# Low halves of the gate and up weights: two DMAs on negated rounded weights instead of GpSimd subtractions

**Profiler page.** One profiled execution on the slowest core, in us unless ns is written; L12 is line 12 of the kernel. 1 busy time (PEld: TensorE's weight loads), 2 busy tenths in 40 slices (PEclk: granted clock), 3 DMA queues, 4 the chain that ended last, 5 costly groups with the idle time before them and its releaser, 6 DMA issues.

```text
span 81.4 us, 1266 instructions; the slowest of 8 cores (79.1 to 81.7 us)
## 1 busy us (share of the span) xinstructions
PE 67.4 (83%) x334; PEld 52.0 (64%) x334; DVE 52.7 (65%) x122; ACT 32.9 (40%) x61; POOL 26.3 (32%) x40
## 2 busy tenths in 40 slices
PE   3979999999999639795893299999999969899900
PEld 1244868898677227682580299999998846556600
DVE  0002298846239999999998889479973796833320
ACT  0603596661899994990023373222352200000000
POOL 4200000006923233999999999100000000000000
PEclk9999999999999999999999855599999999999997
DMA  0799979999600000000000000000000000000020
GB/s 0 137 253 197 211 208 272 299 299 326 258 22 4 0 0 0 0 0 4 0 0 0 0 0 0 8 0 0 0 4 0 0 0 0 0 8 0 0 78 15
DMA packets 1820, 5.29 MB, mean 65 GB/s; under 512 B 336, under 2 KB 976, under 8 KB 1424
## 3 DMA queue, kind: packets, MB, share of 16 engines
q1 hardware_dynamic: 1376, 4.89, 22.2%
q10 hardware_dynamic: 432, 0.26, 1.5%
HBM read 5.02 MB, written 0.13 MB: 63 GB/s over the span
## 4 chain that ended last, share of the span: by engine, by line
PE 56%; DVE 18%; issue 11%; DMA 5%; ACT 5%; DVEq 1%; ACTq 0%
PE bank L318 56%; DMA x_sb<-x 5%; DVE work L1060 2%; DVE work L1194 2%; DVE work L928 2%; DVE v_base L986 2%; DVE hz L1069 2%; DVE bound L923 1%; DVE bound L912 1%; ACT v_exp L672 1%; ACT v_one L679 1%; DVE uC L1048 1%; ACT v_exp L677 1%; ACT normed L681 1%; DVE seg L929 1%
## 5 line engine op out<-in xcount | busy, mean ns | idle before, releaser
L318 PE MATMUL bank<-work,w_down 128*128 128x256 f32 x36 | 9.9, 400 | 0.9 <-DVE work L1194 0.9
L761 ACT ACTIVATE work<-bank 128x512 f32<-128x512 f32 x9 | 5.4, 599 | 10.2 <-PE bank L318 10.2
L1194 DVE TENSOR_TENSOR work<-work,bank 128x512 f32<-128x512 f32 x8 | 5.4, 688 | 3.8 <-PE bank L318 3.8
L318 PEld LDWEIGHTS bank<-work,w_down 128*128 128x128 f32 x36 | 6.1, 189 | 2.6 <-issue 1.5
L318 PE MATMUL bank<-warm 128*128 128x512 bf16 x18 | 6.6, 488 | 1.4 <-DVE warm L1004 1.4
L872 POOL TENSOR_TENSOR w_gate_lo<-w_gate,w_gate_hi 128x384 fp32r<-128x384 f32 x6 | 6.8, 1130 | 0.0
L1189 DVE TENSOR_TENSOR work<-work,bank 128x512 f32<-128x512 f32 x9 | 6.2, 684 | 0.9 <-PE bank L318 0.9
L872 POOL TENSOR_TENSOR w_up_lo<-w_up,w_up_hi 128x384 fp32r<-128x384 f32 x6 | 6.2, 1038 | 0.0
L837 POOL TENSOR_SCALAR scale<-mod 128x1 f32<-128x1 f32 x1 | 0.2, 237 | 15.6 <-ACT mod L711 15.6
L318 PE MATMUL bank<-x_sb,center 128*128 128x256 f32 x6 | 2.7, 582 | 2.8 <-ACT w_skip L726 2.2
L318 PE MATMUL bank<-h_hi,w_gate_hi 128*128 128x256 f32 x18 | 4.7, 351 | 0.0
(11 more groups left out here) (194 smaller groups left out, 162.9 us busy)
## 6 DMA issues: line engine op xcount, KB each, us to landing
w_gate<-w_gate_in SPq DMA_DIRECT2D x1, 1152.0 KB, 9.6
w_up<-w_up_in SPq DMA_DIRECT2D x1, 1152.0 KB, 12.6
w_down<-w_down_in SPq DMA_DIRECT2D x1, 1152.0 KB, 15.2
lates<-lates_in SPq DMA_DIRECT2D x1, 272.0 KB, 6.2
setup<-setup_in SPq DMA_DIRECT2D x1, 263.0 KB, 5.1
w_mod<-w_mod_in SPq DMA_DIRECT2D x1, 256.0 KB, 5.9
projs<-projs_in SPq DMA_DIRECT2D x1, 144.0 KB, 5.6
x_sb<-x ACTq DMA_DIRECT2D x1, 128.0 KB, 4.1
```

The source lines that it names most:

```text
L318: return nc.tensor.matmul(out, lhsT, rhs, start=start, stop=stop)
L761: A(sg[:, q % SG_RING], ps_g[q % 2][:], ACT.Silu).then_inc(sg_ready, 1)
L1194: V.tensor_mul(act_o[:, q], act_o[:, q], ps_comb[q % 2][:]).then_inc(weighed_ready, 1)
```

**Starting point.**

| | before |
|---|---|
| median of 3 runs | 85.11 us (84.58 to 85.31) |
| profiled execution, its time | 85.26 us |
| its span, slowest core | 81.7 us (all cores 79.1 to 81.7) |
| PE busy | 67.4 us (83%) x334 |
| DVE busy | 52.7 us (65%) x122 |
| ACT busy | 32.9 us (40%) x61 |
| POOL busy | 26.3 us (32%) x40 |
| mean granted TensorE clock, slowest core | 0.951 |

**Computes.**

```python
x = x + ga * mamba(layernorm(x) * (1 + ca) + sa)          # x: 2048 tokens x 128
h = layernorm(x) * (1 + cb) + sb
topk, tw = route(h, router_w, bias)                       # 4 of 16 experts
combine = (one_hot(topk, E) * tw[..., None]).sum(1)
g = einsum('td,edf->etf', h, gate_w)                      # 16 experts, 128 x 128 each
u = einsum('td,edf->etf', h, up_w)
y = einsum('etf,efd->etd', silu(g) * u, down_w)
routed = einsum('etd,te->td', y, combine)
shared = silu(h @ sh_gate_w) * (h @ sh_up_w) @ sh_down_w  # two more units of 128
out = x + gb * (routed + shared)
```

**Modification.** ScalarE rounds the weights with the sign reversed, `minus = round(-w)`. GpSimd issues four DMAs that copy `minus` into the low tile, each after its piece was rounded, and then four DMAs that add the full weights to it in place, each after its copy has landed: `lo = minus + w`. The activations are negated in the same manner, so that minus times minus gives the sum its sign: `minus_hi = round(-h)`, `h2_hi = round(h)`, `minus_lo = -h - minus_hi`. TensorE waits for the whole first nine units of gate (then of up) instead of for three units of each, and takes its operands in a changed order. There are twelve GpSimd instructions less and one VectorE instruction more.

```diff
 # gate_up (TensorE)
-                            pe.wait_ge(lo_ready, 2 * ((unit(q) + 1) // LOW_PIECE) + k + 1)
-                        for part in (w_hi, w_lo):
-                            for i in range(2):
-                                mm(target[...], part[k][:, unit(q) + i], h2_hi[:], ...)
+                            pe.wait_ge(minus_ready, 2 * (unit(q) // 9) + k + 1)
+                            pe.wait_ge(lo_ready[2 * ((unit(q) + 1) // 9) + k], 16)
+                        for i in range(2):
+                            mm(target[...], w_minus[k][:, unit(q) + i], minus_hi[:], ...)
                         if q == 0 and k == 0:
-                            pe.wait_ge(mid_dve.sem, mid_dve.done("h_lo", t))
+                            pe.wait_ge(mid_dve.sem, mid_dve.done("h_hi", t))
                         for i in range(2):
-                            last = mm(target[...], w_hi[k][:, unit(q) + i], h2_lo[:], ...)
+                            mm(target[...], w_lo[k][:, unit(q) + i], h2_hi[:], ...)
+                        if q == 0 and k == 0:
+                            pe.wait_ge(mid_dve.sem, mid_dve.done("minus_lo", t))
+                        for i in range(2):
+                            last = mm(target[...], w_minus[k][:, unit(q) + i], minus_lo[:], ...)
 # ScalarE
-                    nc.scalar.copy(w_hi[k][:, units], (w_gate, w_up)[k][:, units]).then_inc(hi_ready, 1)
+                    nc.scalar.activation(w_minus[k][:, units], (w_gate, w_up)[k][:, units], ACT.Copy, scale=-1.0).then_inc(minus_ready, 1)
-                    A(h2[:], xs[:], ACT.Identity, bias=sb_).then_inc(md.step("h"), 1)
+                    A(h2[:], xs[:], ACT.Identity, bias=sb_, scale=-1.0).then_inc(md.step("h"), 1)
 # GpSimd; SPLITS = [(0, slice(0, 9)), (1, slice(0, 9)), (0, slice(9, 18)), (1, slice(9, 18))]
                 def low_weights():
-                    for piece in range(PIECES):
-                        units = slice(piece * LOW_PIECE, (piece + 1) * LOW_PIECE)
-                        for k in range(2):
-                            pool.wait_ge(hi_ready, 2 * (piece * LOW_PIECE // 9) + k + 1)
-                            G.tensor_sub(w_lo[k][:, units], (w_gate, w_up)[k][:, units], w_hi[k][:, units]).then_inc(lo_ready, 1)
+                    for n, (k, units) in enumerate(SPLITS):
+                        pool.wait_ge(minus_ready, n + 1)
+                        G.dma_start(w_lo[k][:, units], w_minus[k][:, units]).then_inc(lo_copied[n], 16)
+                    for n, (k, units) in enumerate(SPLITS):
+                        pool.wait_ge(lo_copied[n], 16)
+                        G.dma_start(w_lo[k][:, units], (w_gate, w_up)[k][:, units], accum_op=ALU.add).then_inc(lo_ready[n], 16)
 # VectorE, tail
-                    V.scalar_tensor_tensor(xs[:], ps_xc2, one_cb, sq2[:], ALU.mult, ALU.mult).then_inc(mid_dve.step("xs"), 1)
+                    V.scalar_tensor_tensor(xs[:], ps_xc2, minus_cb, sq2[:], ALU.mult, ALU.mult).then_inc(mid_dve.step("xs"), 1)
                     m_wait("xs")
-                    V.tensor_scalar(h2_hi[:], xs[:], sb_, None, ALU.add).then_inc(mid_dve.step("h_hi"), 1)
-                    m_wait("h_hi")
-                    V.scalar_tensor_tensor(h2_lo[:], xs[:], sb_, h2_hi[:], ALU.add, ALU.subtract).then_inc(mid_dve.step("h_lo"), 1)
+                    V.tensor_scalar(minus_hi[:], xs[:], sb_, None, ALU.subtract).then_inc(mid_dve.step("minus_hi"), 1)
+                    V.tensor_scalar(h2_hi[:], xs[:], -1.0, sb_, ALU.mult, ALU.add).then_inc(mid_dve.step("h_hi"), 1)
+                    m_wait("minus_hi")
+                    V.scalar_tensor_tensor(minus_lo[:], xs[:], sb_, minus_hi[:], ALU.subtract, ALU.subtract).then_inc(mid_dve.step("minus_lo"), 1)
```

More of the change, by code:

```diff
@@ L60 @@
              "zC", "d_far", "d_near", "scan0", "scan1", "hz0", "hz1"]
-FRONT_POOL = ["ones", "eps", "minus_one", "ident0", "ident", "center0", "center", "combs", "one_cb", "sign0", "sign", "size0", "size", "gates",
+FRONT_POOL = ["ones", "eps", "minus_one", "ident0", "ident", "center0", "center", "combs", "minus_cb", "sign0", "sign", "size0", "size", "gates",
               "scaled0", "scaled1", "uz", "A_neg", "zuC", "t_direct", "p0", "p1", "t_one0", "t_one1"]
@@ L64 @@
 MID_ACT = ["sq", "lnv", "rstd", "h", "x2", "explog"]
-MID_DVE = ["xs", "h_hi", "h_lo", "combine", "cT_hi", "cT"]
+MID_DVE = ["xs", "minus_hi", "h_hi", "minus_lo", "combine", "cT_hi", "cT"]
 ROUTER_STEPS = 24
@@ L144, in build_program @@
         sb_, cb_ = mod[:, 1:2], mod[:, 2:3]
-        one_cb, ga_bounded, gb_bounded = (scale[:, k:k + 1] for k in range(3))
+        minus_cb, ga_bounded, gb_bounded = (scale[:, k:k + 1] for k in range(3))
         warm = sb("warm", [P, 1], BF16)
@@ L190, in build_program @@
         xs, sq2, h2 = sb("xs", [P, OWN]), sb("sq2", [P, OWN]), sb("h2", [P, OWN])
-        h2_hi, h2_lo = sb("h2_hi", [P, OWN], F32R), sb("h2_lo", [P, OWN], F32R)
+        h2_hi, minus_hi, minus_lo = (sb(k, [P, OWN], F32R) for k in ("h2_hi", "minus_hi", "minus_lo"))
         x2, out_sb = sb("x2", [P, OWN]), sb("out_sb", [P, OWN])
-        w_hi = [sb("w_gate_hi", [P, UNITS, P], F32R), sb("w_up_hi", [P, UNITS, P], F32R)]
+        w_minus = [sb("w_gate_minus", [P, UNITS, P], F32R), sb("w_up_minus", [P, UNITS, P], F32R)]
         w_lo = [sb("w_gate_lo", [P, UNITS, P], F32R), sb("w_up_lo", [P, UNITS, P], F32R)]
@@ L226, in build_program @@
             for engine, names in (("pe", FRONT_PE), ("act", FRONT_ACT), ("dve", FRONT_DVE), ("pool", FRONT_POOL)))
-        hi_ready, lo_ready = sem("hi_ready"), sem("lo_ready")
+        minus_ready, lo_ready = sem("minus_ready"), [sem(f"lo_ready{n}") for n in range(4)]
+        lo_copied = [sem(f"lo_copied{n}") for n in range(4)]
         yg_ready = sem("yg_ready")
@@ L489, in gate_up @@
                         if t == 0:
-                            pe.wait_ge(lo_ready, 2 * ((unit(q) + 1) // LOW_PIECE) + k + 1)
-                        for part in (w_hi, w_lo):
-                            for i in range(2):
-                                mm(target[:, i * OWN:(i + 1) * OWN], part[k][:, unit(q) + i], h2_hi[:],
-                                   start=part is w_hi and i == 0, stop=False)
+                            pe.wait_ge(minus_ready, 2 * (unit(q) // 9) + k + 1)
+                            pe.wait_ge(lo_ready[2 * ((unit(q) + 1) // 9) + k], 16)
+                        for i in range(2):
+                            mm(target[:, i * OWN:(i + 1) * OWN], w_minus[k][:, unit(q) + i], minus_hi[:], start=i == 0, stop=False)
                         if q == 0 and k == 0:
-                            pe.wait_ge(mid_dve.sem, mid_dve.done("h_lo", t))
+                            pe.wait_ge(mid_dve.sem, mid_dve.done("h_hi", t))
                         for i in range(2):
-                            last = mm(target[:, i * OWN:(i + 1) * OWN], w_hi[k][:, unit(q) + i], h2_lo[:], start=False, stop=i == 1)
+                            mm(target[:, i * OWN:(i + 1) * OWN], w_lo[k][:, unit(q) + i], h2_hi[:], start=False, stop=False)
+                        if q == 0 and k == 0:
+                            pe.wait_ge(mid_dve.sem, mid_dve.done("minus_lo", t))
+                        for i in range(2):
+                            last = mm(target[:, i * OWN:(i + 1) * OWN], w_minus[k][:, unit(q) + i], minus_lo[:], start=False, stop=i == 1)
                         last.then_inc(done, 1)
@@ L541, in tail @@
                     last.then_inc(mid_pe.step("logits"), 1)
-                    pe.wait_ge(mid_dve.sem, mid_dve.done("h_hi", t))
+                    pe.wait_ge(mid_dve.sem, mid_dve.done("minus_hi", t))
                     for q in range(8):
@@ L836, in gates @@
                     act_wait("mods")
-                    G.tensor_scalar(one_cb, cb_, 1.0, None, ALU.add).then_inc(front_pool.step("one_cb"), 1)
+                    G.tensor_scalar(minus_cb, cb_, -1.0, 1.0, ALU.mult, ALU.subtract).then_inc(front_pool.step("minus_cb"), 1)
                     G.tensor_scalar(sign, gate, 0.0, 2.0, ALU.is_ge, ALU.mult).then_inc(front_pool.step("sign0"), 1)
```

**Effect.** The edit cost 3.6% of the run time.

| | before | after |
|---|---|---|
| median | 85.11 us (84.28 to 87.90, 5 runs) | 89.04 us (87.69 to 94.21, 5 runs) |
| ratio | 1 | 1.0355, 95% interval 1.0246 to 1.0465 |
| PE busy, core 7 | 67.4 us | 67.4 us |
| DVE busy, core 7 | 52.7 us | 48.0 us |
| POOL busy, core 7 | 26.3 us | 19.6 us |

The account below looks back on a forecast made before the run. The prediction took TensorE to set the pace, delayed by the first low-half additions queued behind four copies. Its sum was 85.1 + 4.2 (late first up part) + 0.5 (clock) = 89.8 us, range 85.9 to 97.0 us.

Parts of the forecast that it names:

- TensorE paces the kernel from the first gate product on: Feed-forward matmuls: TensorE sets the pace, running without a real gap for almost 20 us; first up part 4.2 us late.
- About 2 us to the first byte: Start of the GpSimd-issued copies: an estimated 2 us from the earliest issue at 38.73 us until data moves.
- 1.4 us for each copy: Low-half copies of 576 KB: each takes some 1.4 us of the transfer engines, judged from three 1152 KB loads.
- the end of four copies: Copies issued ahead of the first addition: 38.7 + 2 + 5.6 = 46.3 us.
- An addition costs twice a copy: Adding DMAs: 2.8 us each plus 1 us to report; first gate part near 50.1 us, first up part near 52.9.
- `xs`, the VectorE step that opens the feed-forward part, up to 1.4 us sooner: VectorE check steps ahead of `xs`: without GpSimd subtractions beside them, `xs` may start up to 1.4 us sooner.
- Half a microsecond for a longer stretch at low clock: TensorE's clock: drops further during the longer idle stretch, adding 0.5 us to the time.
- The later pieces arrive in time: Low-half pieces after the first gate and up parts: wanted only after four pairs, so no further wait.
- The total, 85.1 + 4.2 + 0.5: Whole kernel: time before, late first up part and clock allowance sum to 89.8 us.
- The strongest case for the other side: Low-half transfers: additions overlap copies at load speed, first parts by 46 us, 83.7 us; faster by over 1% given 0.12.

**Why the prediction was right, and the step that missed.**

The forecast was 89.8 us; the median measured was 89.04 us, and 88.1 us by the ratio (1.0355 times 85.11). The main cause is TensorE's wait for the low halves of the weights: it stood idle for 4.79 us ahead of the first gate product and for 1.35 us ahead of the first up product, each time until an adding DMA had landed. Before the change the first gate product had waited for no weights. With the low tile not read and all eight transfers left in, the first gate product started 4.9 us sooner and the output step came 8.2 us sooner; the lowest time was 78.86 us against 87.48 us. With only the signs reversed and GpSimd computing the low halves, the kernel took 84.86 us beside 85.24 us for the kernel before. All times of single steps below are from core 7 and counted from a GpSimd product that lies ahead of the change in both kernels. Step by step:

- TensorE paces the kernel from the first gate product on, and what lies on the path is the two first additions. This held: after the up product it had no wait for a later piece of weights. The first up product came 4.19 us later than before; 4.2 us was forecast.
- About 2 us to the first byte, 1.4 us for each copy, and so the end of four copies 18.1 us after the common product (46.3 us on the forecast's clock). The transfers began 1.3 us after the first issue, and the four copies took 6.0 us, 1.5 us each, so that their data was through near 17.8 us. The two errors nearly cancelled. GpSimd saw the last copy landed only 1.3 us after that. The Trainium skill ("DMA: Bandwidth & Descriptors", section "Anatomy of one DMA — SWDGE (gpsimd) path") gives a DMA issued by GpSimd a fixed 2.0 us and 436 GB/s, which makes 3.35 us for 576 KB as an estimate; the trace shows 4.0 us from the first issue to its landing, with three more copies issued behind it.
- An addition costs twice a copy, 2.8 us, with 1 us to report. It took 3.0 us, at 200 GB/s against 380 GB/s for copies, and was seen about 1 us after its data was through. With plain copies in place of the additions the first up product came 2.55 us sooner.
- `xs`, the VectorE step that opens the feed-forward part, up to 1.4 us sooner. It came 1.9 us sooner. The step looked only at the gap behind the inverse deviation (1.44 us before, 0.10 us after). Ahead of it, the two `hz` products of VectorE shrank from 2.02 to 1.21 us and gave ScalarE its input 0.57 us sooner. The gain was swallowed by the wait for the weights, as the sum had it. The Trainium skill ("SBUF — State Buffer", section "Who interferes with whom") states that a VectorE instruction with two inputs in SBUF contends with a GpSimd instruction that reads SBUF. The trace agrees for `hz`, 2.02 us beside the subtractions and 1.21 us without.
- Half a microsecond for a longer stretch at low clock. The low stretch did grow, from 6.8 to 10.2 us, but 3.9 us of it lay in TensorE's idle time, so no more work was done at low clock than before. From the first up product to the output step the kernel took 0.34 us longer.
- The later pieces arrive in time. They did, but only in this order of the queue: with the first half's additions ahead of the third and fourth copy, the fifth pair waited 1.65 to 2.75 us.
- The total, 85.1 + 4.2 + 0.5. This step was mis-sized, and that it landed close is partly luck. Inside the core the loss was 4.5 us, as forecast at 4.7. The time rose by only 3.6%, 3.0 us (2.1 to 4.0 us by the interval), because the part of it that lies outside the longest span shrank from 3.1 to 4.0 us to 1.5 to 1.7 us. The sum took that part as fixed. It shrank also with GpSimd computing the low halves, and did not with seven unused semaphores and one unused tile added to the kernel before; its reason was not found.

The strongest case for the other side, 83.7 us with additions at load speed beside the copies, did not occur: additions ran at half the rate of copies, and after them. Even with plain copies in their place the output step came 1.55 us later than before the change; the 84.48 us of that kernel lie near 83.7 us only because its part outside the span is 2 us shorter.

**What to carry to other kernels.**

Price a chain of DMAs by what its queue must move before the first byte that is wanted, and take an adding transfer at twice a copy: here 6 us of copies and 3.0 us for each addition stood ahead of weights that 13 us of subtractions in small pieces had delivered in time. Moving work off an engine that was never waited for frees nothing by itself; what it gave here, 1.9 us on VectorE, was lost because the replacement was late. If copies can be avoided, so that the tile is filled earlier in another way, the additions alone nearly fit: in a kernel that did only those, TensorE waited 1.12 us and the output step came 1.65 us sooner than before the change. Compare variants by a late step counted from a common early one as well as by their times: here 2 us that lie outside every core's span made each variant look better beside the kernel before than it was inside the cores.

**What the runs showed of the hardware.**

- TensorE's granted clock fell after idle time, but the same idle time did not bring the same fall on every core. Each core of the kernel before stood idle for 2.87 us ahead of the router product (the small product just ahead of the gate products); on core 7 the granted clock was then at the lower level (1.2 GHz) from about 46.3 to 53.1 us, on five cores for about 7 us and on three for about 3.5 us, and the output step came at 49.3 to 49.4 us on the five and at 48.5 us on the three. In the changed kernel it fell at 46.0 us, 2.2 us into the 4.79 us of idle time, and was back at full speed (2.4 GHz) at 56.3 us. With the low tile not read, the idle time was 1.54 us on each core and none came behind it: five cores kept full clock through the stage, and three fell for about 4 us. The Trainium skill ("TensorE: Matmul & The Clock Gate", section "What's actually happening") states that the clock is cut to 1.2 GHz when TensorE has been idle and goes back to 2.4 GHz when it has been busy; the trace agrees, at granted clocks of 0.50 and 1.00.
- VectorE steps with one small input, two elements per partition, took 0.85 us beside GpSimd's subtractions and 0.17 to 0.23 us without. The length is what was left of GpSimd's instruction: in the kernel with GpSimd's additions, two such steps ended at 43.14 and 44.09 us, and the additions that ran when they began at 43.12 and 44.07 us.
- 4.7 MB of transfers inside SBUF at 200 to 390 GB/s left the length of the matmuls that ran beside them unchanged, 0.40 us for a pair.
